# First batch's high parts earlier, b2 and epsilon on GpSimd, a split first load, and moved orders in later pairs

**Profiler page.** How to read it: one execution, slowest core, us unless ns; L and a number is a source line. 1 busy time by engine, 2 the same in 40 slices (tenths; PEclk the granted TensorE clock), 3 DMA queues, 4 the chain that set the end, 5 groups by cost and what they waited for, 6 DMA issues and landing times.

```text
span 1453.3 us, 19122 instructions
## 1 busy us (share of the span) xinstructions
PE 1442.8 (99%) x6444; PEld 1185.0 (82%) x6444; DVE 949.9 (65%) x1596; ACT 524.8 (36%) x854; POOL 652.7 (45%) x640
## 2 busy tenths in 40 slices
PE   9999999999999999999999999999999999999999
PEld 5778888888888888888888888888888888888887
DVE  6899786775567756667557675577656676554444
ACT  4633454232433225232352333433234322432231
POOL 5996466441473514834138341384323743341101
PEclk9999999999999999999999999999999999999999
DMA  7857577553466545564455644646446454364332
GB/s 237 272 165 243 180 245 249 171 195 132 167 224 182 185 148 178 202 212 148 159 192 186 206 151 154 231 146 213 177 137 236 156 191 159 109 218 159 131 109 87
DMA packets 127764, 263.02 MB, mean 181 GB/s; under 512 B 12210, under 2 KB 84402, under 8 KB 119604
## 3 DMA queue, kind: packets, MB, share of 16 engines
q1 hardware_dynamic: 117876, 158.78, 34.3%
q10 hardware_dynamic: 9792, 103.03, 18.3%
HBM read 224.02 MB, written 37.75 MB: 180 GB/s over the span
## 4 chain that ended last, share of the span: by engine, by line
PE 90%; DVE 3%; POOL 3%; issue 2%; ACT 1%; ACTq 0%; DMA 0%; SPq 0%; DVEq 0%; POOLq 0%
PE down L255 15%; PE down L257 15%; PE down L256 15%; PE up_b L255 5%; PE up_b L257 5%; PE up_b L256 5%; PE up_c L257 3%; PE up_c L256 3%; PE up_c L255 3%; PE up_a L255 3%; PE up_a L256 3%; PE up_a L257 3%; DVE g L899 1%; POOL resid L1270 1%; PE aux L518 1%
## 5 line engine op out<-in xcount | busy, mean ns | idle before, releaser
L255 PE MATMUL down<-w,g 128*128 128x512 f32 x1024 | 401.1, 392 | 0.9 <-DVE g L899 0.9
L257 PE MATMUL down<-w,g 128*128 128x512 f32 x1024 | 398.6, 389 | 0.0
L256 PE MATMUL down<-w,g 128*128 128x512 f32 x1024 | 398.5, 389 | 0.0
L1277 POOL TENSOR_TENSOR w<-w_raw,ones 128x256 fp32r<-128x256 f32 x128 | 90.5, 707 | 616.2 <-DMA w_raw<-m_we 616.1
L255 PEld LDWEIGHTS down<-w,g 128*128 128x128 f32 x1024 | 192.3, 188 | 42.4 <-DVE g L899 3.2
L899 DVE TENSOR_TENSOR g<-g_raw,g 128x512 fp32r<-128x512 f32 x256 | 211.4, 842 | 23.1 <-ACT g L671 20.9
L257 PEld LDWEIGHTS down<-w,g 128*128 128x128 f32 x1024 | 192.2, 188 | 40.3
L256 PEld LDWEIGHTS down<-w,g 128*128 128x128 f32 x1024 | 192.3, 188 | 39.0
L663 ACT ACTIVATE g_raw<-up_a,m_b_sb 128x512 f32<-128x512 f32 x64 | 44.1, 690 | 407.7 <-PE up_a L257 383.0
L894 DVE TENSOR_TENSOR g_raw<-up_b,s 128x512 f32<-128x512 f32 x63 | 43.5, 691 | 222.0 <-PE up_b L257 178.3
L671 ACT CAST g<-g_raw 128x512 fp32r<-128x512 f32 x256 | 159.0, 621 | 8.1
(11 more groups left out here) (239 smaller groups left out, 2508.3 us busy)
## 6 DMA issues: line engine op xcount, KB each, us to landing
w<-w_kept ACTq DMA_DIRECT2D x55, 1792.0 KB, 7.6
w<-w_kept SPq DMA_DIRECT2D x56, 768.0 KB, 4.9
w_raw<-m_we SPq DMA_DIRECT2D x128, 128.0 KB, 4.6
out<-resid SPq DMA_DIRECT2D x64, 256.0 KB, 5.2
xTs_raw<-xT SPq DMA_DIRECT2D x56, 256.0 KB, 3.8
xs<-x SPq DMA_DIRECT2D x56, 256.0 KB, 4.9
w_kept<-w SPq DMA_DIRECT2D x8, 1792.0 KB, 7.7
aw_raw<-a_w SPq DMA_DIRECT2D x30, 256.0 KB, 4.5
```

Of the source, the lines that this page charges most:

```text
L255: eng.matmul(bank, a_hi, b_hi, start=opens, stop=False, skip_group_check=True)
L256: eng.matmul(bank, a_hi, b_lo, start=False, stop=False, skip_group_check=True)
L257: return eng.matmul(bank, a_lo, b_hi, start=False, stop=closes, skip_group_check=True)
L1277: eng.tensor_tensor(hi, values, ones[:, :, :].to_broadcast([P, 2, PART]), ALU.mult).then_inc(pool_eh[b], 1)
```

**Timings so far.**

- Time, median of 3 runs: 1453.71 us (1453.48 to 1455.04)
- Profiled execution, its own time: 1455.1 us
- Span of the profiled execution: 1453.3 us
- PE busy: 1442.8 us, 99% of the span, 6444 matmuls
- DVE busy: 949.9 us, 65%
- POOL busy: 652.7 us, 45%
- ACT busy: 524.8 us, 36%
- Chain that ended last: PE 90%, DVE 3%, POOL 3%, issue 2%, ACT 1%
- DMA: 263.02 MB moved, mean 181 GB/s

**Task.**

```python
w1, w2 = W1[language_ids], W2[language_ids]
h = relu(einsum('bsh,bha->bsa', x, w1) + b1[language_ids])      # 512 -> 128
adapted = einsum('bsa,bah->bsh', h, w2) + b2[language_ids]      # 128 -> 512
u = x + adapted
normed = (u - mean(u)) * rsqrt(var(u) + 1e-5)
x = x + normed * gamma[language_ids] + beta[language_ids]

h = gelu(einsum('bni,ih->bnh', x, M_W1) + m_b1)                 # 512 -> 2048
y = concat([h @ M_W2 + m_b2, h @ We[indices] + be[indices]])    # 384 + 128 columns
out = x + y
```

**Modification.** It has five parts. First, the rounding of b2 moves from ScalarE to GpSimd (`pool_b2_hi`), and `act_relu` of the first batch is placed ahead of the load of the second batch's second adapter matrix. Second, the first batch's first adapter matrix is loaded in two transfers, and the first of its four matmuls is issued between the transposes of the third and the fourth part of x. Third, in the first pair the addition of epsilon moves from VectorE to GpSimd. Fourth, the first batch's blocks are rounded before they are copied, and the products of their high parts are issued before the low parts are made; B11's first half sits in another PSUM bank. Fifth, in later pairs VectorE makes two low parts (of C12 and C22) later in each group, in group 2 after the sum `dve_sum_u2`; and in the last group of the last pair, the second half of a `pe_down` follows `pe_p4`.

```diff
-    FIRST_B11, FIRST_B21 = (up_a, down[1]), (down[2], down[1])
+    FIRST_B11, FIRST_B21 = (down[3], down[1]), (down[2], down[1])
...
-    def pe_down(eng, pr, b, k):
+    def pe_down(eng, pr, b, k, halves=range(2)):
...
+    def pe_first_up_part(eng, b, bank, k):
+        if k == 0:
+            eng.wait_ge(in_aw[b][0], 16)
+        if b == 0 and k == 2:
+            eng.wait_ge(in_first_aw, 16)
+        eng.wait_ge(in_xT[b][k], 16)
+        eng.matmul(bank[:, :], aw_tile(first, b, 0)[1][:, LO, k * P:(k + 1) * P], xT_tile(first, b, k)[1][:, LO, :],
+                   start=k == 0, stop=k == KC - 1, skip_group_check=True).then_inc(pe_a1, 1)
...
+        elif i is last_pair and k == GROUPS - 1:
+            pe_down(eng, i, 0, k - 1, (0,))
+            pe_p4(eng, i, k)
+            pe_down(eng, i, 0, k - 1, (1,))
+            return
...
-    def act_b2_hi(eng):
-        eng.wait_ge(in_b2[0], 32)
-        eng.copy(b2_row[:, HI, :], b2_row_raw[:, LO, :]).then_inc(act_b2hi, 1)
...
-    def act_first_part(eng, of, c, bank):
+    def act_first_hi(eng, of, c, bank):
         eng.wait_ge(pe_tr[0], b_count(first, of, c))
+        eng.copy(bo[:, of, c, HI, :], bank[:, :]).then_inc(act_bhi, 1)
+    def act_first_keep(eng, of, c, bank):
         kept = t1[:, c, :] if of == B11 else b21_raw(c)
         eng.copy(kept, bank[:, :]).then_inc(act_kept, 1)
-        eng.copy(bo[:, of, c, HI, :], bank[:, :]).then_inc(act_bhi, 1)
...
     def dve_first_moments(eng, b, t, bank):
...
-        eng.tensor_scalar(var_eps[:, n - 1:n], mean_var[:, b, t, 1:2], EPS, None, ALU.add).then_inc(dve_var, 1)
...
     def dve_step(eng, i, m, k):
...
             dve_sum_c21(eng, i, k - 1)
-            dve_g_lo(eng, i, k - 1, C12)
-            dve_g_lo(eng, i, k - 1, C22)
             dve_g_lo(eng, i, k - 1, C21)
...
+        if k == 1 or k > 2:
+            dve_g_lo(eng, i, k - 1, C12)
+            dve_g_lo(eng, i, k - 1, C22)
         if k % 2 == 0:
             if k >= 2:
                 dve_down_sum(eng, i, 0, k - 1)
...
         dve_sum_u2(eng, i, k)
+        if k == 2:
+            dve_g_lo(eng, i, k - 1, C12)
+            dve_g_lo(eng, i, k - 1, C22)
...
+    def pool_b2_hi(eng):
+        eng.wait_ge(in_b2[0], 32)
+        eng.tensor_tensor(b2_row[:, HI, :], b2_row_raw[:, LO, :], ones[0:B2_ROWS, 0, :].to_broadcast([B2_ROWS, TOK]),
+                          ALU.mult).then_inc(pool_b2hi, 1)
...
     def pool_rsqrt(eng, m, b, t):
         n = b * TT + t + 1
-        eng.wait_ge(dve_var, m.count(2 * TT, n))
+        if m is first:
+            eng.wait_ge(dve_mv, n)
+            eng.tensor_scalar(var_eps[:, n - 1:n], mean_var[:, b, t, 1:2], EPS, None, ALU.add).then_inc(pool_var, 1)
+            eng.wait_ge(pool_var, n)
+        else:
+            eng.wait_ge(dve_var, m.front(2 * TT, n))
         eng.tensor_tensor(rstd[:, n - 1:n], var_eps[:, n - 1:n], minus_half[:, :], ALU.pow).then_inc(pool_rstd, 1)
...
+    def load_first_aw(eng, language):
+        halves = slice(0, D // 2), slice(D // 2, D)
+        for s, landed in zip(halves, (in_aw[0][0], in_first_aw)):
+            eng.dma_start(aw_tile(first, 0, 0)[1][:, LO, s], a_w1[language, :, s]).then_inc(landed, 16)
...
         def _(eng):                                   # SyncE
-            load_aw(eng, first, 0, 0, language)
+            load_first_aw(eng, language)
...
         def _(eng):                                   # TensorE
                 for t in range(TT):
                     pe_first_x_part(eng, 0, t, k)
-            pe_first_up(eng, 0, aux)
+                if k == 2:
+                    pe_first_up_part(eng, 0, aux, 0)
+            for k in range(1, KC):
+                pe_first_up_part(eng, 0, aux, k)
...
             pe_first_down(eng, 1, 2)
             pe_first_down(eng, 1, 3)
+            eng.wait_ge(pool_w1, 2)
+            for c in range(2):
+                eng.wait_ge(act_bhi, b_count(first, B11, c))
+                first_hi(eng, C11, A11, B11, c, c == 0)
             for c in range(2):
                 pe_first_low(eng, B11, c, FIRST_B11[c])
+            eng.wait_ge(act_bhi, b_count(first, B21, 0))
+            first_hi(eng, C11, A12, B21, 0, False)
             pe_first_low(eng, B21, 0, FIRST_B21[0])
-            pe_first_b12(eng, 0)
             eng.wait_ge(b_low, 2)
             pe_first_transpose(eng, B21, 1, FIRST_B21[1])
-            eng.wait_ge(pool_w1, 2)
-            first_half(eng, C11, A11, B11, True, False)
+            for c in range(2):
+                first_lo(eng, C11, A11, B11, c, False)
+            pe_first_b12(eng, 0)
+            pe_first_b12(eng, 1)
+            for c in range(2):
+                first_hi(eng, C21, A21, B11, c, c == 0)
             pe_first_low(eng, B21, 1, FIRST_B21[1])
-            pe_first_b12(eng, 1)
-            first_half(eng, C21, A21, B11, True, False)
+            for c in range(2):
+                first_lo(eng, C21, A21, B11, c, False)
             pe_first_b12(eng, 2)
             pe_first_b12(eng, 3)
             for c in range(2):
                 pe_transpose(eng, first, 1, 2 + c, FIRST_B22[c])
+            first_hi(eng, C11, A12, B21, 1, False)
             eng.wait_ge(b_low, 4)
-            first_half(eng, C11, A12, B21, False, True)
+            for c in range(2):
+                first_lo(eng, C11, A12, B21, c, c == 1)
             first_half(eng, C21, A22, B21, False, True)
...
         def _(eng):                                   # ScalarE
-            act_b2_hi(eng)
             load_b1(eng, first, 1, language)
+            act_relu(eng, first, 0)
             load_aw(eng, first, 1, 1, language)
-            act_relu(eng, first, 0)
...
         def _(eng):                                   # GpSimd
+            pool_b2_hi(eng)
             pool_rsqrt(eng, first, 0, 0)
```

More of the change, by code:

```diff
@@ L137, in build @@
     in_b1, in_vec, in_gamma, in_mb = (sems(n, 2) for n in ("in_b1_", "in_vec", "in_gamma", "in_mb"))
-    in_const = sem("in_const")
+    in_const, in_first_aw = sem("in_const"), sem("in_first_aw")
     out_done = [sems(f"out_done{b}_", TT) for b in range(2)]
@@ L153, in build @@
     dve_xlo, dve_h0lo, b_low, dve_t = (sem(n) for n in ("dve_xlo", "dve_h0lo", "b_low", "dve_t"))
+    pool_var = sem("pool_var")
     dve_u, dve_st, dve_mv, dve_var, dve_gm, dve_x1 = (
@@ L161, in build @@
     act_ready = sem("act_ready")
-    in_b2, act_ones, act_b2hi, dve_b2lo = sems("in_b2_", 2), sem("act_ones"), sem("act_b2hi"), sem("dve_b2lo")
+    in_b2, act_ones, pool_b2hi, dve_b2lo = sems("in_b2_", 2), sem("act_ones"), sem("pool_b2hi"), sem("dve_b2lo")
     pool_first_beta, dve_first_beta = sem("pool_first_beta"), sem("dve_first_beta")
@@ L417, in pe_down @@
         cols = slice(b * PART, b * PART + D)
-        for h in range(2):
+        for h in halves:
             eng.wait_ge(dve_glo[b], pr.count(2 * GROUPS, 2 * k + h + 1))
@@ L437, in pe_down @@
                     last.then_inc(pe_y[b], 1)
-        if opens:
+        if opens and 1 in halves:
             last.then_inc(pe_h[b], 1)
@@ L465, in pe_adapter_down @@
                      True, True).then_inc(pe_a2, 1)
+    def pe_first_up_part(eng, b, bank, k):
[6 more added lines that the diff above has]
+                   start=k == 0, stop=k == KC - 1, skip_group_check=True).then_inc(pe_a1, 1)
     def pe_first_up(eng, b, bank):
-        eng.wait_ge(in_aw[b][0], 16)
-        wt = aw_tile(first, b, 0)[1]
         for k in range(KC):
-            eng.wait_ge(in_xT[b][k], 16)
-            eng.matmul(bank[:, :], wt[:, LO, k * P:(k + 1) * P], xT_tile(first, b, k)[1][:, LO, :],
-                       start=k == 0, stop=k == KC - 1, skip_group_check=True).then_inc(pe_a1, 1)
+            pe_first_up_part(eng, b, bank, k)
     def pe_first_x_part(eng, b, t, k):
@@ L955, in dve_b2_lo @@
         low = slice(LOW_ROW, B2_ROWS)
-        eng.wait_ge(act_b2hi, 1)
+        eng.wait_ge(pool_b2hi, 1)
         eng.tensor_tensor(b2_row[low, HI, :], b2_row_raw[low, LO, :], raw(b2_row[low, HI, :]),
@@ L1733, in _ @@
             act_w2_hi(eng, 0)
-            act_first_part(eng, B11, 0, FIRST_B11[0])
-            act_first_part(eng, B11, 1, FIRST_B11[1])
-            act_first_part(eng, B21, 0, FIRST_B21[0])
+            for c in range(2):
+                act_first_hi(eng, B11, c, FIRST_B11[c])
+            for c in range(2):
+                act_first_keep(eng, B11, c, FIRST_B11[c])
+            act_first_hi(eng, B21, 0, FIRST_B21[0])
+            act_first_keep(eng, B21, 0, FIRST_B21[0])
             for c in range(2):
@@ L1739, in _ @@
             act_w2_hi(eng, 1)
-            act_first_part(eng, B21, 1, FIRST_B21[1])
+            act_first_hi(eng, B21, 1, FIRST_B21[1])
+            act_first_keep(eng, B21, 1, FIRST_B21[1])
             for c in range(2):
```

**Predicted.** TensorE was taken to bound the kernel nearly everywhere, so only its waits could be gained: 2.4 us for u2, 0.37 for the late wait and 0.4 for the opening, 3.2 off 1453.7, giving 1450.5 us, range 1449.0 to 1452.6.

**Effect.** Change in run time: -0.18%.

The changed kernel took 1451.4 us, the median of 15 runs (1450.71 to 1453.43), against 1454.13 us for the kernel before in the same comparison (15 runs, 1452.34 to 1456.18). The ratio is 0.9982, with a 95% interval of 0.9975 to 0.9989: 1.6 to 3.6 us faster.

A forecast was written before the change was run, and what follows sets the result against it.

The forecast's parts named there:

- A gain of over 0.2%: Outcome for the whole kernel: a time below 1450.8 us, given a chance of 0.53.
- the forecast's main term: Later pairs: moving two subtractions behind u2 in group 2 removes nearly all of seven TensorE waits, 2.4 of 2.6 us.
- priced a wait at 0.37 us: End of kernel: a matmul listed with a 0.20 us wait starts 0.59 us after its neighbour, not 0.22.
- a way to end slower: Late last finish plus new 0.1 us waits in most of 56 later groups, some 6 us: 1457 us; slower's chance 0.04.
- The late `pe_down` at the end: Last group: with `pe_p4` ahead of half a `pe_down`, its input is ready in time, saving 0.37 us.
- The opening: Start of the kernel: earlier b2 and high parts first gain time, but little lasts; 0.4 us kept.
- 0.8 us from b2: Opening: rounding b2 on GpSimd, not ScalarE, starts the adapter's second product some 0.8 us sooner.
- the high parts first: Opening: issuing the high parts' products first saves perhaps 0.6 us more.
- GpSimd's added epsilon: Opening: four extra epsilon additions on GpSimd, estimated at 0.25 us each, eat the earlier start.

**Why the prediction was right in its sum, and where its steps missed.**

The forecast was 1450.5 us, 3.2 less than before, in a range of 1449.0 to 1452.6. Measured were 1451.4 us and, by the intervals of two comparisons, 1.6 to 3.6 and 2.3 to 5.2 us gained; the profiled spans of the two kernels, taken twice each, differ by 3.2 us both times. The median lies inside the range, 0.9 us above the forecast. A gain of over 0.2% was given a chance of 0.53; the first comparison gave 0.18%, the second 0.26%.

**The main cause: VectorE's order in group 2 of the later pairs.** It was the forecast's main term, 2.4 us, and it is what moved the time. Two copies of s1 by ScalarE, one in group 2 of the second pair and one in the last group of all, serve as marks. Between them the old order took 1170.29, 1168.87 and 1169.10 us in three profiles (1169.42 on average), the new one 1167.08, 1167.09 and 1166.91 in three (1167.03), which is 2.4 us less. One of the latter is the old kernel with nothing but the new order, which by the clock was 0.1 to 2.9 us faster; one of the former is the new opening with the old order, by the clock 2.3 us faster to 0.4 slower. So the clock alone doesn't tell the parts of the change apart, and the stages do. With the order moved in group 2 alone, the time from that group's copy of s1 to the next group's fell by 0.5 to 1.3 us in five of the seven later pairs, 4.1 us in all against the first profile of the kernel before, and nothing else between the marks moved by more than 0.02 us. A fourth profile with the new order in all groups took 1169.13 us, with one late transfer that cost some 1.7 us, so not every execution keeps the whole gain.

**How that term was built was wrong in three places.** The forecast said that TensorE waits for the sum u2 once in each of the seven later pairs. Of the seven waits two lay in the first pair, whose order the change leaves alone, and both are still there; the other five lay in five of the seven later pairs. It priced a wait at 0.37 us, from the gap ahead of the matmul that waited. The matmul behind it lost another 0.11 us each time, which makes 0.46 us for a wait for u2 and 2.3 us for five. And it left out the wait that the same order caused for the low part of C21, which VectorE made last of three though TensorE needed it first: in the first profile 0.66 and 0.11 us in the second pair and some 0.25 us in two others. In the second profile of the kernel before, the loss in the second pair and in one of the others was not there, which is most of the 1.4 us by which its stretch between the marks was shorter.

**What was given back was missed too.** The moves in the other groups were named only as a way to end slower, by waits in most groups. They cost in one place: in group 5 the sum of C12 comes some 0.8 us later, and TensorE loses up to 0.2 us in each of six pairs. With the order moved in group 2 alone the stretch between the marks took 1166.22 us, 0.86 less than with all the moves. The sum hasn't changed its place in VectorE's order; the moved subtractions meet GpSimd at the expert's weights (1.07 us in place of 0.61 for an operation), GpSimd's additions slide by 0.84 us, and one of them meets the first of the two finishes (the last step of a tile's layer norm) ahead of the sum (1.63 us in place of 0.79). The missed gains and the missed losses nearly cancel, and so the term came out at its size: that is luck.

**The late `pe_down` at the end** was forecast to give 0.37 us and gave some 0.5: from the last mark to the end the kernels took 37.89 to 37.95 us without the change, one of them with the new order alone, and 37.38 to 37.40 with it. The mechanism was right, the price again short by the second matmul's loss.

**The opening** was forecast at 0.8 us from b2 and perhaps 0.6 from the high parts first, of which 0.4 would last, because GpSimd's added epsilon would eat the rest. The 0.8 is there on average: the adapter's second product began at 12.67, 11.90, 13.01 and 12.96 us with the old opening and at 11.86, 11.71 and 11.96 with the new one (in the profile with 11.90 ScalarE rounded b2 at 9.06 us, in the others at 10.14 or later). TensorE then came to the first matmul that needs GpSimd's low part of the weights 0.7 us earlier on average, but waited 1.04 to 1.18 us there in place of 0.48 to 0.52: this matmul began at 44.10, 43.36, 44.48 and 44.43 us before and at 44.50, 44.05 and 43.51 after, the same on average. The gain is eaten, as said, but not by the epsilon alone. From the second product to this matmul it took 31.43 to 31.47 us in five profiles with epsilon on VectorE, one of them the changed kernel with only the epsilon moved back; with epsilon on GpSimd it took 31.55 us where the first weights landed in time, and 32.64 and 32.34 where GpSimd waited 1.30 and 1.01 us for them. So the four additions, forecast to eat the earlier start, cost 0.1 us by themselves; they do use up GpSimd's slack (0.32 us ahead of the last root and 0.81 behind it), and VectorE's last finish then waits 0.7 to 1.1 us for that root. That late weights would have come through less with this slack kept is likely, but no run shows it.

By the mark in the second pair the new opening is nevertheless 1.05 us ahead (246.15 on average of four against 245.10 of three, but the ranges overlap). Most of the difference arises at the end of group 1 of the first pair, where TensorE waits for low parts from GpSimd, 0.81 to 2.03 us with the old opening and 0.81 to 0.92 with the new, and this follows the landing of the next pair's x: ScalarE could use its second part 5.6 to 7.5 us after the issue of the first with the old opening, and 6.0 us or less after it with the new. Why it does was not tried and stays open. So the opening's term of 0.4 was likely too small, and its size isn't settled. With epsilon back on VectorE the mark stood at 244.47 us, no further than the earliest with epsilon on GpSimd (244.48): whether any cost of the epsilon lasts to the mark could not be told.

The first two profiles alone would have led the other way: they put the changed opening 0.57 us behind. Three more profiles of the old opening showed that the first one had the earliest mark of the four, and two more of the new one that the first had the latest of its three.

**What to carry to other kernels.**

When an engine makes several things in a row, put the one first that the saturated engine needs first, and move only in the step that shows the wait: here, by one profile against three, that step alone gave 0.86 us more than moving all of them, while the clock could not tell the two apart. A wait of TensorE can cost more than its entry, here 0.46 us for entries of 0.19, and shorter ones aren't listed; measure it by the distance of the starts, over the next matmul as well. Before a change of a few microseconds is explained from one profile of each kernel, cut both at marks and look at a second profile: a stage whose length hangs on transfers moved by 1.9 us with the same code.

**What the runs showed of the hardware that was not expected.**

VectorE's subtraction of two operands in SBUF took 0.69 us at the median of 256 and up to 1.83 us; in group 2 of the second pair of the kernel before, three took 5.23 us, 1.74 each. GpSimd was adding on SBUF at the same time and slowed as well, its operation from 1.29 to 1.75 us (timeline of GpSimd, kernel before):

```profile
243.64 1.29 POOL L1240 TENSOR_TENSOR xs<-xs,vecs 128x512 f32<-128x512 f32 x1
244.88 1.75 POOL L1238 TENSOR_TENSOR x<-xs,vecs 128x512 f32<-128x512 f32 x1
246.72 1.63 POOL L1240 TENSOR_TENSOR xs<-xs,vecs 128x512 f32<-128x512 f32 x1
```

The sum u2, which reads one operand from PSUM, took 0.67 to 0.69 us in all of its 63 occurrences, in 34 of which GpSimd was at work beside it for over half of the time. By the Trainium skill, page "SBUF — State Buffer", section "Who interferes with whom", a VectorE instruction with two SBUF inputs contends with a GpSimd instruction that reads SBUF, and one with at most one SBUF input, outside the 2-port modes, does not; the trace agrees, with 1.74 us against 0.69 for the former and no change for the latter. So an order on VectorE also decides what it meets on GpSimd: of the 256 subtractions 55 took over 1 us in the kernel before, 92 with the order moved in all groups and 44 with it moved in group 2 alone, and VectorE was busy for 949.9, 961.4 and 935.6 us. In group 5 the traces show how that reaches TensorE, over GpSimd's delayed additions and a slower finish. It may also be why the old order was early enough in some pairs and executions and too late in others, and why the old stretch between the marks varied by 1.4 us; no run took the overlap away there, so that stays an inference.
